# Entry stage of a four-layer graph kernel: GpSimd waits for placed tiles to land

## The edit

A chunk is now placed only when the chunk just before it has landed whole, not the chunk eight before. In chunks 0 to 35 there is another wait in the middle: the fifth tile is issued only when the first four tiles of the chunk have landed. Chunks 36 to 42 wait only between chunks, that is, for every eight tiles. The semaphores and their counts are the same ones. Nothing else differs.

```diff
     HELD_BACK = 36
+    HALF = Q // 2
...
             for c in range(LATE):
-                if c >= RING:
-                    pool.wait_ge(placed[c % RING], 128 * (c // RING))
+                if c >= 1:
+                    pool.wait_ge(placed[(c - 1) % RING], 128 * ((c - 1) // RING + 1))
                 if c == HELD_BACK:
                     pool.wait_ge(s_tallied, NHOT)
                     pool.wait_ge(tallied, NHOT + 1)
                 for q in range(tiles(c)):
                     at = cols(c).start + q
+                    if q == HALF and c < HELD_BACK:
+                        pool.wait_ge(placed[c % RING], 128 * (c // RING) + 16 * HALF)
                     pool.indirect_dma_start(k.O[:, at, :], None, x,
```

## The program it belongs to

```python
def _L0_gnn_ref(x, W, b, src, dst):
    ones = jnp.ones(src.shape[0], dtype=x.dtype)
    deg_out = jax.ops.segment_sum(ones, src, num_segments=N_NODES)
    deg_in = jax.ops.segment_sum(ones, dst, num_segments=N_NODES)
    inv_sqrt_out = jnp.where(deg_out > 0, jax.lax.rsqrt(deg_out), 0.0)
    inv_sqrt_in = jnp.where(deg_in > 0, jax.lax.rsqrt(deg_in), 0.0)
    h = x @ W
    coef = inv_sqrt_out[src] * inv_sqrt_in[dst]
    msg = h[src] * coef[:, None]
    agg = jax.ops.segment_sum(msg, dst, num_segments=N_NODES)
    return agg + b
...
x = _layernorm(x + _L0_gnn_ref(x, L0_gnn_W, L0_gnn_b, src, dst), axis=-1)
x = _layernorm(x + _L1_gnn_ref(...), axis=-1)
x = _layernorm(x + _L2_gnn_ref(...), axis=-1)
x = _layernorm(x + _L3_gnn_ref(...), axis=-1)
return x
```

## Baseline

| what | before |
|---|---|
| median of 3 runs | 4223.26 us (4213.18 to 4223.56) |
| profiled execution, its own time | 4213.88 us |
| span of the profiled execution | 4212.1 us |
| busy in the span: PE / PE weight load / DVE / ACT / POOL | 51% / 39% / 65% / 49% / 64% |

### Profiler output for the unedited kernel

One profiled execution on the slowest core, in us unless ns is written; L12 is line 12 of the kernel. 1 busy time (PEld: TensorE's weight loads), 2 busy tenths in 40 slices (PEclk: granted clock), 3 DMA queues, 4 the chain that ended last, 5 costly groups with the idle time before them and its releaser, 6 DMA issues. The chain is left out here.

```text
span 4212.1 us, 43121 instructions
## 1 busy us (share of the span) xinstructions
PE 2139.4 (51%) x9550; PEld 1663.0 (39%) x9550; DVE 2727.5 (65%) x10673; ACT 2077.4 (49%) x4598; POOL 2694.7 (64%) x2760
## 2 busy tenths in 40 slices
PE   5578657777767887855555548777720000000000
PEld 2244117666667776733333337777720000000000
DVE  8899878777745555557777757777744444444444
ACT  8699206656622222234444436665654554544545
POOL 7477766666556666556666556666646666666666
PEclk9899658777855555555555556666655555555555
DMA  1111785555445555445555434444422222222221
GB/s 51 51 40 41 205 253 157 137 136 142 133 145 166 177 168 174 156 131 178 174 168 178 159 114 162 155 164 153 154 76 70 74 69 70 74 66 73 74 66 51
DMA packets 361452, 524.78 MB, mean 125 GB/s; under 512 B 221626, under 2 KB 230607, under 8 KB 360938
## 3 DMA queue, kind: packets, MB, share of 16 engines
q1 hardware_dynamic: 267050, 366.82, 26.0%
q0 software_dynamic: 94144, 155.21, 15.6%
HBM read 230.29 MB, written 291.54 MB: 124 GB/s over the span
## 5 line engine op out<-in xcount | busy, mean ns | idle before, releaser
L2171 PE MATMUL l_psR<-l_diag,l_ones 128*128 128x128 f32 x2 | 0.8, 500 | 1099.9 <-DVE l_diag L2024 1099.9
L1629 POOL DMA_INDIRECT l_G<-t,src x391 | 408.7, 1045 | 227.8 <-issue 104.5
L1307 POOL DMA_INDIRECT l1a_G<-t,src x391 | 376.8, 964 | 257.4 <-DMA l1a_G<-t,src 120.3
L1946 POOL DMA_INDIRECT out<-O,nidx x392 | 385.0, 982 | 233.9 <-issue 107.0
L1307 POOL DMA_INDIRECT l1b_G<-t,src x391 | 375.8, 961 | 238.5 <-DMA l1b_G<-t,src 111.6
L1929 POOL DMA_INDIRECT l_G<-t,src x391 | 375.5, 960 | 166.8 <-issue 118.8
L2171 PEld LDWEIGHTS l_psR<-l_diag,l_ones 128*128 128x128 f32 x2 | 0.5, 313 | 1100.0 <-DVE l_diag L2024 1100.0
L975 POOL DMA_INDIRECT l_G<-xs,src x327 | 310.2, 949 | 169.0 <-issue 87.2
L642 POOL DMA_INDIRECT O<-x_pad,nidx x344 | 326.8, 950 | 104.7 <-issue 104.7
L207 ACT ACTIVATE O<-O,l_shift,l_rstd 128x96 f32<-128x96 f32 x784 | 291.2, 453 | 27.2 <-DVE l_shift L201 27.2
L1479 PE MATMUL l1b_psE<-l1b_G,ident 128*128 128x384 f32 (+1 forms) x198 | 160.2, 913 | 253.2 <-DMA l1b_G<-t,src 253.2
(11 more groups left out here) (347 smaller groups left out, 6904.0 us busy)
## 6 DMA issues: line engine op xcount, KB each, us to landing
h<-l_G SPq DMA_DIRECT2D x96, 392.0 KB, 2.4
t<-l1b_t_out SPq DMA_DIRECT2D x48, 768.0 KB, 3.7
h<-l_G SPq DMA_DIRECT2D x48, 768.0 KB, 3.8
xs<-en_y SPq DMA_DIRECT2D x48, 392.0 KB, 3.7
t<-l_t_out SPq DMA_DIRECT2D x48, 392.0 KB
l_H<-t SPq DMA_DIRECT2D x48, 392.0 KB, 3.2
en_y<-x_pad SPq DMA_DIRECT2D x48, 384.0 KB, 5.0
t<-l_tr_out SPq DMA_DIRECT2D x48, 384.0 KB
```

Of the source, the lines that this page charges most:

```text
L1307: pool.indirect_dma_start(tile(c)[:, q, :], None, table, bass.IndirectOffsetOnAxis(k.src[:, at:at + 1], 0))\
L1629: pool.indirect_dma_start(tile(c)[:, q, :], None, table, bass.IndirectOffsetOnAxis(k.src[:, at:at + 1], 0))\
L1946: pool.indirect_dma_start(out, bass.IndirectOffsetOnAxis(k.nidx[:, at:at + 1], 0), k.O[:, at, :], None, bounds_check=NP - 1, oob_is_err=Fa ...
```

## Timing with the edit

The kernel now needs 3.4% more time.

The changed kernel takes 4366.77 us (median of 8 runs, 4360.57 to 4368.86), the kernel before 4221.12 us in the same session (8 runs, 4213.18 to 4223.56). The ratio is 1.0345, with a 95% interval from 1.0334 to 1.0356: slower by 145.7 us. The span of the profiled execution is 4362.2 us.

What follows compares the result with a forecast made beforehand. GpSimd's placing was to become the entry's last strand: four-tile groups, then held-back chunks, to about 733 us, layer 0 near 737 instead of 606 us, 131 us later. Forecast 4352 us, between 4315 and 4385 us.

Steps and rivals of the forecast that it cites:

- the mechanism: GpSimd's placing in the entry: 78 waits stop issuing until the last gather lands; layer 0 starts 131 us later.
- Two terms of the sum: Entry: about 1.45 us for each quiet wait, and layer 0 near 737 us after placing to about 733 us.
- The price of a wait in the quiet stretches: GpSimd's placing: 1.77 us idling at layer 0's such wait against 0.30 us, so about 1.45 us each.
- The price beside the scaling's transfers: Placing between 440 and 590 us: landing takes 4.0 us instead of 2.5 us, so a wait costs about 3 us.
- The way out of the block: Entry's end to layer 0: placing ends at about 733 us, layer 0 starts near 737 us.
- the 16 us: Entry: the placing's slack beside the strand of histograms, looks and scaling that ends at 603.8 us; some 16 us.
- Nothing paid back: Entry: no gain seen; ScalarE reads no wait on GpSimd's gathers, and a faster look would not matter.
- The strongest counter-case: Placing: waits under 0.2 us, 78 fit the slack, time stays 4223 us; held unlikely, within 0.3% given 4%.

## Looking back

### Why the prediction was right, and which terms were small

The prediction said 4352 us, 129 us over the 4223 us it started from (its own sum came to 131 us); measured were 145.7 us. The direction and the mechanism held. Two terms of the sum were too small, by some 9 us and 4 us, and both errors went the same way.

**Main cause: the placing became the last strand of the entry, because GpSimd stands still 78 times for the rest of a landing.** The idling comes to 178.5 us; at 0.30 us for each plain issue, 78 gathers would have had 23.4 us, so 155.1 us are new, and the placing's last gather starts 154.1 us later. Less the slack of 10.7 us (below), 143.4 us are left at the start of layer 0. The difference of the times, 4366.77 us against 4221.12 us, has an interval of about 141 to 150 us, which holds it.

**That a wait costs the landing, not the waiting, is shown.** With 76 waits in the same places, but for landings at least four issues old, the time was back at the kernel before's (ratio 1.0004, 0.9995 to 1.0013). Four issues take 5.0 us; in that kernel the landing has a median of 2.5 us, and of 4.1 us beside the scaling's transfers. With the waits in the middle of the chunks left out, 42 waits remain and the loss is 74.3 us instead of 145.7 us. The price can be estimated from the landing and the gather's own time. In the quiet stretch behind the scaling a gather that waited started 0.94 + 1.86 = 2.80 us after the start of the one before, so the 2.5 us of landing must count from that start. What is left of the landing when the gather ends is then 2.5 - 0.94 = 1.56 us in the quiet stretches and 3.9 - 0.94 = 2.96 us beside the scaling's transfers; measured were 1.56 to 1.63 us and 3.09 us over a plain issue.

The Trainium skill, in "DMA: Bandwidth & Descriptors", section "Anatomy of one DMA — SWDGE (gpsimd) path", gives a fixed cost of about 2.0 us for a DMA that GpSimd issues, most of it the receipt of the last write. The trace agrees in size in the quiet stretches: 2.5 us from issue to landing for a gather of 48 KB. Beside the scaling's transfers it was 3.9 us, more than that figure, and no run here splits the landing into its parts. Back-to-back issues 1.25 us apart hide it.

**The price of a wait in the quiet stretches, 1.45 us, was a little small.** It came from one such wait in layer 0, of 1.77 us. The kernel before had 40 of them in that line (its line 975):

```profile
  DMA l_G<-xs,src: 79.7, 40
```

Their mean of 1.99 us, 1.69 us over a plain issue, would have been nearer to the 1.61 us over a plain issue that the changed kernel's 58 waits outside the scaling average. The changed kernel idled 1.93 us at each of 42 waits during the histograms, 1.63 us over a plain issue, and the first of them alone took 4.74 us; in the quiet stretch behind the scaling it was 1.86 us, 1.56 us over. Over the 58 waits that makes some 9 us more than predicted, which is how much later the placing ended (741.9 us instead of about 733 us).

**The price beside the scaling's transfers, about 3 us, was right.** Twenty waits took 67.7 us, 3.39 us each, 3.09 us over a plain issue. Put into the kernel before, seven waits there took 22.2 us, and seven in the histograms' stretch 12.4 us: the same wait costs nearly twice as much, as the landing takes 3.9 us at the median instead of 2.5 us.

**The way out of the block was mis-sized.** The prediction let layer 0 start 4 us after the placing's end. From the end of the last gather (741.86 us) to layer 0's first it was 8.15 us, and the same 8.15 us in two other kernels whose placing ended last. So the slack before was 10.7 us (606.6 less 587.8 and 8.15), not the 16 us that the prediction read off the rows. Two runs show it, both with seven of the new waits put into the kernel before: 10.1 us of delay in the histograms' stretch left the time alone (ratio 0.9999), and 20.0 us of delay later on moved layer 0 by 9.3 us (ratio 1.0033).

The trace of the kernel before holds both ends of that slack. Each engine closes the block with a drain (line 527; 528 in the changed kernel). Kernel before first, with SyncE's last store and its landing, then the changed kernel; the duration of a drain is in ns, its start in us:

```profile
L527 POOLq DRAIN  x1: 22199/22199/22199, 572.8 to 572.8; - x1
603.30 0.32 SPq L622 DMA_DIRECT2D xs<-en_y  x1
DMA to landing us min/median/max: 2.2/2.2/2.2
L527 SPq DRAIN  x1: 7/7/7, 605.7 to 605.7; - x1
...
L528 SPq DRAIN  x1: 7/7/7, 605.8 to 605.8; - x1
L528 POOLq DRAIN  x1: 17142/17142/17142, 732.0 to 732.0; - x1
```

GpSimd's drain was over at 595.0 us in the kernel before, 7.2 us after the end of its last gather. SyncE was later: it waited until its last store had landed at 605.5 us and reached the end of the block at 605.7 us. The slack of 10.7 us lies between these two; VectorE's last instruction, from which the prediction counted, was not what ended the entry. In the changed kernel GpSimd's drain ended last, at 749.1 us, and layer 0's first gather followed 0.9 us later.

**Nothing paid back, as predicted.** ScalarE was busy 100% of the histograms with fewer gathers beside it too, the last look started at 589.5 us instead of 588.9 us, and VectorE's last instruction of the entry, behind the scaling, started at 603.7 us instead of 603.8 us. The strongest counter-case, that a wait costs under 0.2 us, is what happens with old landings, but not with the landing just issued.

The profiled executions differ by 150.1 us, 6.7 us more than the shift at the start of layer 0. The profiled execution of the kernel before lay 7.2 us under its median (4213.88 us against 4221.12 us), that of the changed kernel 2.9 us under its own (4363.88 us against 4366.77 us). The kernel with seven waits during the histograms shows a similar 6.4 us in its span with layer 0 starting 0.1 us later and no difference in its time. So this is put down to the spread between executions, which is likely but not shown.

### What to carry to other kernels

A stream of small gathers needs several in flight: a wait on the landing just issued costs the landing's remainder each time, while a wait on one that is older than a landing's length costs nothing. If the number in flight has to be bounded, wait for the group before the last one. Before slowing a side strand, take its slack at the hand-over to the next block: from the end of that strand's own drain to the point where the last of the other engines reaches the block's end, which can be a wait for a store's landing, and not from one last instruction to the other.

### What the runs showed of the hardware

The way out of the entry took longer when GpSimd was last: 8.15 us from the end of its last gather to the next block's first one (in the changed kernel, with waits for every eight, and with seven waits beside the scaling). Some 7.3 us of it pass until GpSimd's drain at the end of the block is over. In the kernel before that drain was over 7.2 us after the last gather, though its last two gathers took 4.0 and 4.6 us to land, against 2.4 and 2.5 us in the changed kernel: so the landing does not set when the drain ends, and what does was not tried. When SyncE was last, as in the kernel before, layer 0's first gather started 1.1 us after the last store had landed (605.5 to 606.6 us).

The landing of a 48 KB gather went from 2.5 us to 3.9 us at the median while loads and stores of 384 and 392 KB filled the queues (DMA share 0.96 to 0.97 from 480 to 587 us in the changed kernel), though GpSimd's own time for a gather stayed at 944 ns.
